# Graph attention layer: where the scores of four units cut a K and V projection

**Profiler page.** How to read it: one execution, slowest core, us unless ns; L and a number is a source line. 1 busy time by engine, 2 the same in 40 slices (tenths; PEclk the granted TensorE clock), 3 DMA queues, 4 the chain that set the end, 5 groups by cost and what they waited for, 6 DMA issues and landing times.

```text
span 579.5 us, 9274 instructions; the slowest of 8 cores (578.5 to 579.5 us)
## 1 busy us (share of the span) xinstructions
PE 547.6 (95%) x3511; PEld 362.6 (63%) x3511; DVE 459.0 (79%) x560; ACT 313.7 (54%) x393; POOL 71.5 (12%) x61
## 2 busy tenths in 40 slices
PE   4798989999999999999999999999999897999995
PEld 1666646666666655666666666666643376888884
DVE  5877688689999988998998899789969896544436
ACT  1575445667555655655565565566559743243330
POOL 2430001001001000100100010000000123443431
PEclk9998999999999999999999999999999998999998
DMA  8843154323223221331323111310044209000002
GB/s 232 277 130 90 2 160 80 76 73 93 15 80 102 29 93 37 92 56 40 106 24 92 40 37 3 110 37 1 2 141 150 59 15 287 5 1 0 2 2 77
DMA packets 35791, 42.70 MB, mean 74 GB/s; under 512 B 17347, under 2 KB 17347, under 8 KB 35738
## 3 DMA queue, kind: packets, MB, share of 16 engines
q1 hardware_dynamic: 35738, 42.01, 27.6%
HBM read 40.72 MB, written 1.11 MB: 72 GB/s over the span
## 4 chain that ended last, share of the span: by engine, by line
PE 73%; DVE 14%; ACT 6%; issue 5%; DMA 0%; ACTq 0%; POOLq 0%; SPq 0%; POOL 0%; DVEq 0%
PE f_w_ps L2322 22%; PE f_acc_ps L2415 15%; PE f_s_ps L2403 14%; PE f_acc_ps L2531 8%; PE f_acc_ps L2541 4%; DVE f_sums L2057 3%; PE f_w_ps L2311 3%; PE f_s_ps L2541 3%; ACT f_prob L1864 3%; ACT f_prob_late L1864 3%; DVE f_prob_late L2038 2%; DVE f_prob L2038 2%; PE f_w_ps L2302 1%; PE f_acc_ps L2370 1%; DVE f_stats L1924 1%
## 5 line engine op out<-in xcount | busy, mean ns | idle before, releaser
L2322 PE MATMUL f_w_ps<-f_wkv,f_zt 64*128 64x512 f32 x768 | 186.2, 391 | 0.0
L2322 PE MATMUL f_w_ps<-f_zt,f_wkv 64*128 64x512 f32 x720 | 180.0, 391 | 0.2 <-DVE f_kst L2015 0.2
L2322 PEld LDWEIGHTS f_w_ps<-f_zt,f_wkv 64*128 64x128 f32 x720 | 133.4, 186 | 17.6 <-DVE f_kst L2015 0.7
L2322 PEld LDWEIGHTS f_w_ps<-f_wkv,f_zt 64*128 64x128 f32 x768 | 137.8, 186 | 10.0
L2403 PE MATMUL f_s_ps<-f_q,f_kst 64*128 64x512 f32 x726 | 113.3, 414 | 5.0 <-ACT f_prob_late L1864 1.9
L1864 ACT ACTIVATE f_prob_late<-f_s_ps,f_top,f_x_scale 128x1024 f32<-128x1024 f32 x60 | 72.5, 1208 | 75.2 <-PE f_s_ps L2403 64.7
L1864 ACT ACTIVATE f_prob<-f_s_ps,f_top,f_x_scale 128x1024 f32<-128x1024 f32 x61 | 73.7, 1208 | 72.6 <-PE f_s_ps L2403 62.7
L2403 PEld LDWEIGHTS f_s_ps<-f_q,f_kst 64*128 64x128 f32 x726 | 62.6, 184 | 59.4 <-issue 23.9
L2038 DVE TENSOR_TENSOR f_prob<-f_prob,f_edge 128x1024 f32<-128x1024 f32 x60 | 73.2, 1220 | 22.4 <-ACT f_prob L1864 21.7
L2038 DVE TENSOR_TENSOR f_prob_late<-f_prob_late,f_edge 128x1024 f32<-128x1024 f32 x60 | 73.3, 1221 | 15.1 <-ACT f_prob_late L1864 15.1
L2057 DVE TENSOR_TENSOR f_sums<-f_sums,f_prob 128x1024 f32<-128x1024 f32 x60 | 73.4, 1223 | 2.6 <-ACT f_prob L1864 0.7
(11 more groups left out here) (145 smaller groups left out, 573.6 us busy)
## 6 DMA issues: line engine op xcount, KB each, us to landing
f_xt<-in_xt SPq DMA_DIRECT2D x32, 256.0 KB, 4.5
f_adj<-in_adj_t SPq DMA_DIRECT2D x16, 512.0 KB, 5.0
f_w_raw<-in_w SPq DMA_DIRECT2D x4, 2048.0 KB, 13.0
f_z<-in_x SPq DMA_DIRECT2D x28, 256.0 KB, 2.9
f_ht<-in_h_target SPq DMA_DIRECT2D x4, 256.0 KB, 3.6
f_sums<-in_Wq SPq DMA_DIRECT2D x2, 512.0 KB, 7.0
f_v<-in_x SPq DMA_DIRECT2D x1, 1024.0 KB, 10.6
f_sums<-in_Wk SPq DMA_DIRECT2D x2, 512.0 KB, 13.9
```

What stands on the lines that cost most here:

```text
L2322: last = pe.matmul(task_bank(task), x, y, start=((part, k, i) == (0, 0, 0)), stop=False)
```

**Old kernel.**

| | before |
|---|---|
| time, median of 3 runs | 581.89 us (581.45 to 581.95) |
| profiled execution: its own time / span of its slowest core | 581.35 / 579.5 us |
| TensorE matmul busy | 547.6 us (95%) |
| VectorE / ScalarE busy | 459.0 (79%) / 313.7 us (54%) |
| one chunk of the 24 groups, 218.5 to 269.1 us: PE / VectorE / ScalarE busy | 50.38 / 46.36 / 30.56 of 50.60 us |
| granted TensorE clock in that chunk | 1.00 |
| weight loads of scores waiting for exponentials, 117 to 420 us | 17.0 us, 48 times |

**Task.**

```python
hs = layer_norm(x, ln1_scale, ln1_bias)             # 4096 x 512, source
ht = layer_norm(h_target, ln1_scale, ln1_bias)      # 4096 x 512, target
q = (ht @ Wq + bq).reshape(T, 8, 64) / sqrt(64)
k = (hs @ Wk + bk).reshape(S, 8, 64)
v = (hs @ Wv + bv).reshape(S, 8, 64)
logits = einsum('thd,shd->hts', q, k)
logits = where(adj[None] != 0, logits, -1e30)
probs = softmax(logits, axis=-1)
ctx = einsum('hts,shd->thd', probs, v).reshape(T, D)
h = layer_norm(ht + ctx @ Wo + bo, ln2_scale, ln2_bias)
out = h + gelu(h @ W1) @ W2
return layernorm(x + out)
```

**Patch.**

```diff
-PIECES = (0, 3 * KT, 9 * KT // 2, 6 * KT)
+PIECES = (0, 2 * KT, 4 * KT, 6 * KT)
```

**Outcome.** Change in run time: -0.31%.

| | before | after |
|---|---|---|
| time, median of 20 runs each | 581.78 us | 580.02 us |
| ratio, 95% interval | | 0.9969 (0.9962 to 0.9976) |
| profiled execution: its own time / span of its slowest core | 581.35 / 579.5 us | 579.65 / 577.8 us |
| one group of four units | 12.67 us | 12.58 us |
| weight loads of scores waiting for exponentials, 117 to 420 us | 17.0 us, 48 times | none |

The kernel is faster by 0.31%, or 581.78 x 0.0031 = 1.8 us (1.4 to 2.2 by the interval).

A forecast was written before the change was run, and what follows sets the result against it. TensorE was taken to bound the 24 groups: 0.40 us gained less 0.32 for the drain, net 0.08 a group, 1.9 us in all, giving 580.0 us, 8 times in 10 between 576.8 and 583.8.

The forecast's parts named there:

- TensorE is the bound in the groups: In the 24 groups TensorE stops only where a unit's scores wait for the previous unit's exponential, which empties the score tile.
- Both waits go with 8 slots: Third and fourth scores of a group, losing 0.32 and 0.08 us, no longer wait, with 0.2 us and more to spare.
- just fit: Second scores after the first 8 slots: their weight load comes at 208.23, the exponential they need ends at 208.15.
- Gain 0.40 us a group: Claimed saving in each group from removing the waits of the third scores (0.32 us) and fourth scores (0.08 us).
- The halves change places at slot 12: Inside the second piece, the wait for slot 11's last matmuls has no scores to hide it, so TensorE must drain.
- The drain costs 0.32 us: At slot 12: matmul 0.39, release 0.05 and refill 0.11, less the 0.229 us a slot takes anyway.
- Net 0.08 us a group: Claimed gain per group after the drain; over 24 groups 1.9 us, giving 580.0 us.
- The chance of a slower kernel: TensorE's own release 0.15 us later, drain 0.47, time 583.6 us; chance 0.22 for slower by over 0.2%.
- VectorE and ScalarE have room: Claimed that these two engines can absorb so small a gain, 1.9 us in all.

**Why the time fell by 1.8 us, as forecast, and where the terms were off.**

The main cause: in each of 24 groups the change takes away two waits of TensorE for the exponential that empties the score tile, and lays one wait of TensorE for its own matmuls where nothing covers it.

The waits for exponentials were worth 0.44 us a group: with 12, 6 and 6 slots and exponentials of half the length (half of the targets left out) a group fell from 12.67 to 12.23 us, and the time by 9.8 us, to between 571.2 and 572.0. The wait at slot 12 costs 0.39 us: with 8, 8 and 8 slots and no wait and no change of halves a group took 12.19 us, against 12.58 with it, and the time was 571.4 and 572.2 us, 8.2 below that of the changed kernel. At its old place that wait had cost 0.03 us: with 12, 6 and 6 slots and neither wait nor change of halves a group took 12.64. So 0.44 + 0.03 - 0.39 = 0.08 us a group, where the groups before and after differ by 0.09. A gain of 9.8 us and a loss of 8.2 leave 1.6; the times differ by 1.8.

- **TensorE is the bound in the groups, and the score tile's exponential is what stops it.** Right in 21 of the 24 groups: with short exponentials the same pieces of 12, 6 and 6 slots ran 1.7% faster (ratio 0.9831, 0.9813 to 0.9848). Not in the first three: from the first scores to a projection that waits for VectorE's part of K, the chain of waits runs mostly through VectorE, and this stretch took 37.44 us before, 37.21 after, 37.02 with short exponentials and 37.19 with 8, 8 and 8 slots and no drain.
- **Both waits go with 8 slots.** Right: the 48 waits of scores for exponentials, 17.0 us of the weight loads' time, are gone. The second scores were said to just fit; they do, since short exponentials in the changed kernel left a group at 12.59 us.
- **Gain 0.40 us a group.** A little small: 0.44. Where scores flow into the products with V, 0.77 us from start to start replaced 0.87, 0.10 where 0.08 was counted; the rest, 0.02, is within what the rows resolve.
- **The halves change places at slot 12, now inside the second piece, and nothing hides the wait.** Right, and settled apart from the rest: with the wait kept and the halves not changed a group took the same 12.58 us, and without the wait 12.19.
- **The drain costs 0.32 us.** This is the term that was most off: 0.37 us in the timeline, 0.39 by the runs, a fifth more, and the 0.03 that the wait had cost at its old place was not set against it. The release from TensorE to itself came 0.08 us behind the modelled end (209.71 + 0.39 = 210.10, weight load at 210.18), where 0.05, the release after an exponential, was taken.
- **Net 0.08 us a group, 580.0 us.** It came out at 0.09 and 580.02, in part by luck: the gain was 0.04 short, and so was the loss (0.39 less the old 0.03, against 0.32), and the two cancel. Counting 24 equal groups did no harm here: the first four (from their first scores to those of the fifth group), three of which follow VectorE, fell by 49.50 - 49.18 = 0.32 us, which is 4 x 0.08. The chance of a slower kernel that was given, for a drain of 0.47 us, was not idle: the drain came out in the middle between 0.32 and 0.47.
- **VectorE and ScalarE have room.** Right for this gain, but not for the 0.39 us that the drain takes. With the drain away, the first four groups together fell by 49.18 - 48.77 = 0.41 us in place of 4 x 0.39, since VectorE leads there. In the chunk from 217.33 to 266.10 us VectorE had room even then, busy for 46.39 of 48.77 us, and TensorE was busy all the time.

What a wait of an engine for its own work forfeits begins with the overlap of successive matmuls. The Trainium skill, TensorE: Matmul & The Clock Gate, Step-by-step: what each phase is for, says that the end of one matmul overlaps the start of the next, so that a stream costs less than its matmuls one by one. The trace agrees, with a matmul of 0.39 us modelled and a slot every 0.227 us. This overlap is 0.16 of the 0.37 us lost; the release, 0.08, and the 0.11 from the weight load (210.18) back to the steady pace (one slot ahead of 210.52) are most of the rest.

**What to carry to other kernels.**

A wait that costs next to nothing (here 0.03 us a group) owes that to what stands between it and its producer, and elsewhere it has another price (0.39). Before work is cut into other pieces, list the waits inside the pieces, those of an engine for itself too, and price each at its new place; here one such wait gave back 8.2 of 9.8 us. When the gain left is a small difference, two runs that take away one side each tell more than the kernel's own time. And multiply only by the groups in which the engine is the bound, here 21 of 24.

**What the runs showed of the hardware that was not expected.**

An exponential of 128x512 elements took 0.78 us where 128x1024 takes 1.21: half the elements cost 64% of the time. And the weight load that waited for TensorE's own last matmul started 0.08 us behind that matmul's end, the one that waited for ScalarE's exponential 0.05 us behind its end. The end of a matmul is modelled, so the difference is no measure of the two releases; but staying on one engine did not make the handover visibly cheaper.
